# A sequence layer whose states and gates are computed one tile ahead of the projection, with the norm a round later and the input clip at the first product

**Profiler page.** One profiled execution on the slowest core, in us unless ns is written; L12 is line 12 of the kernel. 1 busy time (PEld: TensorE's weight loads), 2 busy tenths in 40 slices (PEclk: granted clock), 3 DMA queues, 4 the chain that ended last, 5 costly groups with the idle time before them and its releaser, 6 DMA issues.

```text
span 2453.0 us, 31321 instructions; the slowest of 8 cores (2431.8 to 2453.0 us)
## 1 busy us (share of the span) xinstructions
PE 2224.4 (91%) x9664; PEld 972.8 (40%) x9664; DVE 1474.0 (60%) x2322; ACT 800.5 (33%) x1028; POOL 496.7 (20%) x409
## 2 busy tenths in 40 slices
PE   4878888887788679999999999998999999999998
PEld 2333333332333224444444444443444444444443
DVE  1655565555565537767667576556666666666564
ACT  1343434343444325545544454440101010101111
POOL 1522442243234100000000000002222121212120
PEclk9987777788887779999999999999999999999999
DMA  9544344444553684664664644574434343343432
GB/s 176 121 142 133 116 119 140 141 131 129 158 173 114 180 171 148 172 169 142 174 160 149 166 135 128 170 255 151 178 129 174 138 163 151 150 161 140 163 137 95
DMA packets 203010, 370.38 MB, mean 151 GB/s; under 512 B 75360, under 2 KB 140896, under 8 KB 194272
## 3 DMA queue, kind: packets, MB, share of 16 engines
q1 hardware_dynamic: 183952, 279.51, 35.7%
q0 software_dynamic: 10192, 55.32, 10.2%
q10 hardware_dynamic: 8704, 33.56, 3.4%
HBM read 220.10 MB, written 155.32 MB: 153 GB/s over the span
## 4 chain that ended last, share of the span: by engine, by line
PE 75%; DVE 6%; SPq 5%; DMA 5%; issue 4%; ACT 4%; POOL 1%; DVEq 0%; ACTq 0%; POOLq 0%
PE ps L233 8%; PE ps L221 6%; PE ps L346 5%; PE ps L332 5%; PE ps L337 5%; PE ps L365 5%; PE ps L360 5%; PE ps L352 5%; PE ps L324 4%; SPq L982 4%; PE ps L295 4%; PE ps L302 4%; PE ps L289 4%; PE ps L307 4%; PE ps L281 4%
## 5 line engine op out<-in xcount | busy, mean ns | idle before, releaser
L221 PE MATMUL ps<-wo,z 128*128 128x512 bf16 x1024 | 275.2, 437 | 64.8 <-DVE r L447 59.6
L900 POOL TENSOR_TENSOR r<-x1l,b2r 128x1024 f32<-128x1024 bf16 x64 | 165.0, 2599 | 764.5 <-DMA x1l<-x1s 583.2
L233 PE MATMUL ps<-xb,wg 128*128 128x512 bf16 x1024 | 272.0, 418 | 16.8 <-DMA wg<-wg_d 9.5
L824 ACT ACTIVATE rsd<-mv,c_eps 128x2 f32<-128x2 f32 x32 | 9.5, 296 | 606.5 <-DVE mv L660 606.5
L221 PEld LDWEIGHTS ps<-wo,z 128*128 128x128 bf16 x1024 | 110.5, 109 | 226.8 <-issue 177.2
L864 POOL TENSOR_TENSOR z<-zt,xd 128x512 bf16<-128x512 f32 x128 | 173.9, 1363 | 120.1 <-DVE zt L489 120.1
L233 PEld LDWEIGHTS ps<-xb,wg 128*128 128x128 bf16 x1024 | 107.2, 105 | 163.5 <-issue 116.9
L289 PE MATMUL ps<-tt,w1w 128*128 128x512 f16 x512 | 134.5, 386 | 31.8 <-ACT sna L787 16.7
L600 DVE TENSOR_TENSOR hqt<-ps,snb 128x512 f16<-128x512 f32 x128 | 88.3, 690 | 123.4 <-PE ps L295 123.4
L858 POOL TENSOR_SCALAR xd<-xb,vec 128x512 f32<-128x512 bf16 x112 | 87.1, 778 | 367.6 <-PE ps L221 350.9
L818 ACT ACTIVATE snc<-ps,b1o 128x512 f32<-128x512 f32 x128 | 87.9, 687 | 223.7 <-PE ps L307 223.7
(11 more groups left out here) (146 smaller groups left out, 3501.8 us busy)
## 6 DMA issues: line engine op xcount, KB each, us to landing
hqs<-hqt SPq DMA_DIRECT2D x128, 512.0 KB, 3.3
hr<-hqs SPq DMA_DIRECT2D x32, 2048.0 KB, 7.9
xt<-xtm SPq DMA_DIRECT2D x64, 512.0 KB, 4.7
out_d<-r ACTq DMA_DIRECT2D x32, 1024.0 KB, 4.0
xb<-xfm POOLq DMA_DIRECT2D x16, 1024.0 KB, 9.9
w1f<-w_d SPq DMA_DIRECT2D x16, 1024.0 KB, 7.0
x1s<-x1st SPq DMA_DIRECT2D x64, 256.0 KB, 2.3
xqs<-t SPq DMA_DIRECT2D x64, 256.0 KB, 2.2
```

The costliest lines, as they stand in the source:

```text
L221: mm = E.matmul(ps[2 + i % 3][:, :], z[:, k, m * 128:(m + 1) * 128], wo[:, k, eh * 512:(eh + 1) * 512], start=(k == 0), stop=(k == DC - 1))
L233: mm = E.matmul(ps[5 + (8 * t + e) % 3][:, :], wg[:, k, e * 128:(e + 1) * 128], x[:, k, :], start=(k == 0), stop=(k == DC - 1))
L900: E.tensor_tensor(out=r2[n % 3][:, blk, :], in0=x1l[:, blk, :], in1=b2r[:], op=ALU.add).then_inc(sem["xi"], 1)
```

**Old kernel.**

| what | value |
|---|---|
| median of 3 runs (lowest, highest) | 2453.1 us (2443.37, 2576.89) |
| profiled execution: its own time / its span | 2454.92 us / 2453.0 us |
| span of the 8 cores, profiled execution | 2431.8 to 2453.0 us |
| granted TensorE clock, mean of the cores | 0.928 to 0.947 |
| busy: PE / DVE / ACT / POOL | 2224.4 / 1474.0 / 800.5 / 496.7 us |

**Reference program.**

```python
# state-space layer
u, gate = split(x @ W_in.T)
b_t  = u @ W_state.T
dt_t = min(softplus(u @ W_dt.T + b_dt), 10)
decay = clip(exp(-dt_t * (softplus(A_log) + 1e-4)), 0, 1)
h = decay * h + (1 - decay) * b_t          # scan over the 4096 tokens
z = (h @ W_C.T) * silu(gate) + x * D
x = layernorm(x + z @ W_out.T)
# quantized feed-forward layer, 1024 -> 4096 -> 1024
q(v, f) = clip(round(v * 2**f), -128, 127) / 2**f
hid = relu(q(q(x, 4) @ q(w1, 6).T + q(b1, 6), 4))
out = q(hid, 4) @ q(w2, 6).T + q(b2, 6)
x = layernorm(x + out)
```

**Patch.** Rounds of the first stage run from t = -1 to 16, with u = t-1 and a = t+1. A round does the dt and b products of tile a, the projection of tile u, and the gate product of tile a beside the state product of tile t, whose states were scanned in the round before; the gates of tile 0 are computed ahead of the weight product `mT`. Gates (`sg`) have twelve buffers, `xb` three, `xd` four, `hb` two. The projection and the state product share three banks of PSUM. The clamp of dt_t is applied ahead of softplus, and (1 - decay) b_t is one instruction with its sign turned back in `hb`. The norm of tile v = t-2 comes in round t. The clip of the quantized rows goes from `t16` in the first stage to `raw` in the second, and there the differences `tt` of passes 1 to 7 go from DVE to POOL, as do the weight differences of the first stage. In the last rounds the projection of tile 14 alternates with the state product of tile 15, the first transposes start in round 14, and the norm of the last tile is done within the second stage, where later transposes start at other blocks. Six instead of nine weight blocks stay on chip.

```diff
-RES = 9
+RES = 6
 FOFF = 1536.0
 EPS = 1e-5
...
-DT_CAP = 20.0
+DT_V = float(np.log(np.expm1(DT_MAX)))
...
         def _(E):
 
+            E.wait_ge(sem["d_xb0"], 16)
+            for e in range(DC):
...
+                for k in range(DC):
+                    mm = E.matmul(ps[5 + e % 3][:, :], wg[:, k, e * 128:(e + 1) * 128], xb[0][:, k, :],
+                                  start=(k == 0), stop=(k == DC - 1))
+                mm.then_inc(sem["g_mm"], 1)
...
-            for t in range(NT + 1):
-                if t < NT:
-                    x = xb[t % 2]
-                    E.wait_ge(sem[f"d_xb{t % 2}"], 16 * (t // 2 + 1))
-                    if t >= 1:
-                        E.wait_ge(sem["ztv"], 8 * t)
+
+
+            for t in range(-1, NT + 1):
+                u, a = t - 1, t + 1
+                if a < NT:
+                    x = xb[a % 3]
+                    E.wait_ge(sem[f"d_xb{a % 3}"], 16 * (a // 3 + 1))
+                    if a >= 1:
+                        E.wait_ge(sem["vm"], a)
+                    for k in range(DC):
+                        mm = E.matmul(ps[1][:, :], mT[:, k, 128:256], x[:, k, :],
+                                      start=(k == 0), stop=(k == DC - 1))
+                    mm.then_inc(sem["dt_mm"], 1)
+                    if a >= 1:
+                        E.wait_ge(sem["cc"], a)
                     for k in range(DC):
                         mm = E.matmul(ps[0][:, :], mT[:, k, 0:128], x[:, k, :],
                                       start=(k == 0), stop=(k == DC - 1))
...
-                                      start=(k == 0), stop=(k == DC - 1))
-                    mm.then_inc(sem["dt_mm"], 1)
-                if t >= 1:
-                    u = t - 1
+                if t == NT - 1:
+
+                    E.wait_ge(sem["zp"], 8 * t)
+                    E.wait_ge(sem["hbv"], t + 1)
+                    for j in range(DC):
+                        if j < 2:
+                            E.wait_ge(sem["ztv"], 8 * u + 6 + 2 * j)
+                        else:
+                            E.wait_ge(sem["ztv"], 8 * t + j - 1)
...
+                            mm = E.matmul(ps[2 + (16 * u + 8 + 2 * j) % 3][:, :],
...
+                        mm.then_inc(sem["wo_mm"], 1)
+                        if j == 0:
+                            E.wait_ge(sem["ztv"], 8 * u + 7)
+                        else:
+                            E.wait_ge(sem["r1v"], 8 * u + j)
+                        E.matmul(ps[2 + (16 * u + 9 + 2 * j) % 3][:, :], wc[:, j * 128:(j + 1) * 128],
+                                 hb[t % 2][:], start=True, stop=True).then_inc(sem["y_mm"], 1)
...
+                        if j >= 3:
+                            E.wait_ge(sem["r1v"], 8 * u + j - 2)
+                        elif u < NT - 1:
+                            E.wait_ge(sem["ztv"], 8 * u + 6 + j)
...
+                        for k in range(DC):
...
+                if 0 <= t < NT - 1:
+                    lag = 3 if t == 0 else 1
+                    for e in range(DC + lag):
+                        if e < DC:
+                            i = 8 * a + e
+                            E.wait_ge(sem["silu"], i - 2)
                             for k in range(DC):
-                                mm = E.matmul(ps[2 + i % 3][:, :], z[:, k, m * 128:(m + 1) * 128],
-                                              wo[:, k, eh * 512:(eh + 1) * 512],
-                                              start=(k == 0), stop=(k == DC - 1))
-                            mm.then_inc(sem["wo_mm"], 1)
...
-                        if e >= 1:
-                            y = e - 1
+                        if e >= lag:
+                            y = e - lag
                             if y == 0:
...
-                            if y >= 2:
-                                E.wait_ge(sem["ztv"], 8 * t + y - 1)
-                            E.matmul(ps[y % 2][:, :], wc[:, y * 128:(y + 1) * 128], hb[:],
...
-            E.wait_ge(sem["ztv"], 8 * NT)
+                            if y >= 3:
+                                E.wait_ge(sem["ztv"], 8 * t + y - 2)
+                            elif t >= 1:
+                                E.wait_ge(sem["r1v"], 8 * u + 6 + y)
+                            E.matmul(ps[2 + (16 * t + y) % 3][:, :], wc[:, y * 128:(y + 1) * 128],
+                                     hb[t % 2][:], start=True, stop=True).then_inc(sem["y_mm"], 1)
...
             for j in range(DC):
                 E.wait_ge(sem["m_mm"], j + 1)
-                E.tensor_copy(out=mT[:, j, :], in_=ps[2 + j % 6][:, 0:256]).then_inc(sem["m_cp"], 1)
+                E.tensor_copy(out=mT[:, j, :], in_=ps[2 + j % 3][:, 0:256]).then_inc(sem["m_cp"], 1)
...
-            for t in range(NT + 2):
...
-                if v >= 0:
-                    b = 4 * v + 2
-                    E.wait_ge(sem["t16v"], b + 1)
-                    E.tensor_scalar(out=t16[b % 2][:], in0=t16[b % 2][:], scalar1=FOFF - 128.0,
-                                    scalar2=FOFF + 127.0, op0=ALU.max, op1=ALU.min).then_inc(sem["cl1"], 1)
-                if t < NT:
-                    E.wait_ge(sem["dt_mm"], t + 1)
-                    E.tensor_scalar(out=e1[:], in0=ps[1][:, :], scalar1=vec[:, 0:1], scalar2=DT_CAP,
+            for t in range(-1, NT + 1):
...
+                    E.wait_ge(sem["dt_mm"], a + 1)
+                    if a >= 1:
+                        E.wait_ge(sem["sp"], a)
+                    E.tensor_scalar(out=e1[:], in0=ps[1][:, :], scalar1=vec[:, 0:1], scalar2=DT_V,
                                     op0=ALU.add, op1=ALU.min).then_inc(sem["vm"], 1)
...
-                if t < NT:
-                    E.wait_ge(sem["sp"], t + 1)
-                    E.tensor_scalar(out=dec[:], in0=dec[:], scalar1=DT_MAX, scalar2=negrate[:, 0:1],
-                                    op0=ALU.min, op1=ALU.mult).then_inc(sem["ld"], 1)
...
-                if t < NT:
-                    E.wait_ge(sem["decv"], t + 1)
-                    E.tensor_scalar(out=cb[:], in0=dec[:], scalar1=-1.0, scalar2=1.0,
-                                    op0=ALU.mult, op1=ALU.add).then_inc(sem["omd"], 1)
...
-                    E.wait_ge(sem["bt_mm"], t + 1)
-                    E.tensor_tensor(out=cb[:], in0=cb[:], in1=ps[0][:, :], op=ALU.mult).then_inc(sem["cc"], 1)
...
+                    if e == 1 and a < NT:
+
+                        E.wait_ge(sem["decv"], a + 1)
+                        E.wait_ge(sem["bt_mm"], a + 1)
+                        E.scalar_tensor_tensor(out=cb[:], in0=dec[:], scalar=1.0, in1=ps[0][:, :],
+                                               op0=ALU.subtract, op1=ALU.mult).then_inc(sem["cc"], 1)
+                    if e == 2 and a < NT:
+                        init = 0.0 if a % (NT // 2) == 0 else h[(a - 1) % 2][:, TA - 1:TA]
+                        E.wait_ge(sem["cc"], a + 1)
+                        E.tensor_tensor_scan(out=h[a % 2][:], data0=dec[:], data1=cb[:], initial=init,
+                                             op0=ALU.mult, op1=ALU.add).then_inc(sem["scan"], 1)
...
+                        E.tensor_scalar(out=hb[a % 2][:], in0=h[a % 2][:], scalar1=-1.0, scalar2=None,
+                                        op0=ALU.mult, op1=ALU.bypass).then_inc(sem["hbv"], 1)
...
+                        if u == NT - 1 and j in (1, 3):
...
+                                E.tensor_scalar(out=raw[0][:, hf, k0:k0 + 4], in0=raw[0][:, hf, k0:k0 + 4],
+                                                scalar1=FOFF - 128.0, scalar2=FOFF + 127.0,
+                                                op0=ALU.max, op1=ALU.min).then_inc(sem["rk"], 1)
+                                E.wait_ge(sem["rk"], qd + 1)
+                                E.tensor_scalar(out=raw[0][:, hf, k0:k0 + 4], in0=raw[0][:, hf, k0:k0 + 4],
+                                                scalar1=FOFF, scalar2=None, op0=ALU.subtract,
+                                                op1=ALU.bypass).then_inc(sem["rq"], 1)
...
-                        if e == 6:
-                            E.wait_ge(sem["w1q"], 2 * g + 2)
-                            E.tensor_tensor(out=wd[:, S1, :], in0=w1h[:, 3, :], in1=wd[:, A22, :],
-                                            op=ALU.add).then_inc(sem["w1d"], 1)
...
+            E.wait_ge(sem["nrate"], 1)
+            for t in range(-2, NT + 1):
+                a, v = t + 1, t - 2
+                for m in range(-1, 4):
+                    if m == 1 and 0 <= a < NT:
+                        E.wait_ge(sem["vm"], a + 1)
+                        E.activation(out=e1[:], in_=e1[:], func=AF.Exp).then_inc(sem["ex"], 1)
+                        E.wait_ge(sem["ex"], a + 1)
+                        if a >= 1:
+                            E.wait_ge(sem["scan"], a)
+                        E.activation(out=dec[:], in_=e1[:], func=AF.Ln, bias=c_one[:]).then_inc(sem["sp"], 1)
+                        E.wait_ge(sem["sp"], a + 1)
```

(133 more changed lines are left out.)

534 lines of the change are left out of this document (240 added, 294 removed).

**Estimate beforehand.** The matrix engine was taken to set the first stage's pace, with two stops a tile and a reduced clock. Gains of 165 us there and 45 at the border, less 10 in the second stage, sum to 200: 2253 us, range 2185 to 2340.

**After the run.** Run time went down by 3.3%.

The changed kernel takes 2366.9 us (median of 5 runs), the kernel before 2443.4 us (median) in the runs beside it. The ratio is 0.967, with a 95% interval of 0.965 to 0.970: 3.3% faster, about 80 us, where 200 were forecast. Single runs of either kernel in which the cores of a die ran at a lower clock are left out of the ratios.

What follows compares the result with a forecast made beforehand.

Steps and rivals of the forecast that it cites:

- The first stage: First stage, 15 tiles: 5 us of idle and 6 us of clock regained a tile, 11 us each, 165 us gained.
- two stops of the matrix engine: First stage, each tile: projection waits for DVE, 4.0 us; next dt and b products wait for last gated product, 3.7 us.
- The second stage: Second stage: clips moved there and slower POOL differences lose 10 us.
- The border of the stages: Between first and second stage: transposes started earlier or later, last norm moved into the second; 45 us back.
- The rival that was named: First stage: shared PSUM banks stall matmuls, clock near 0.5, 65 us a tile, 2700 us; within 2% 0.04, slower 0.03.

**Why the prediction was wrong.**

**Main cause.** The change put the differences `tt` of the second stage, four subtractions a pass of 16 weight blocks, on POOL, and there they delay the vector engine, and through it the matrix engine. That took back 63 to 67 us of what the first stage had gained: with these subtractions back on DVE, and nothing else undone, the changed kernel took 2304.1 us instead of 2366.9 (0.9405 of the kernel before instead of 0.9673), and with them alone put on POOL the kernel before took 2516.8 us instead of 2449.9 (ratio 1.0271).

**The first stage: right.** The forecast was 11 us a round: two stops of the matrix engine removed, worth 5 us of idle time, and 6 us of the clock given back. On the slowest cores a round went from 48.9 to 37.4 us, 11.5 us less. Over twelve rounds idle time fell from 8.2 to 4.2 us a round and matmul time from 40.7 to 33.2 us, as the mean clock rose from 0.81 to 1.00. The split is that core's: core 2 of the kernel before, at a clock of 0.87, had 10.2 us of idle time and 38.1 us of matmul time in a round, and has 3.9 and 33.4 after. The idle time that is left comes in short pieces: 2.1 us for the last z (the gated product that the projection needs) and single microseconds for PSUM banks. How much hangs on that was tried by letting the dt and b products wait for the last z, one wait of 5.1 us a round instead of one of 2.1 and the short ones: idle time grew by about 1 us a round, the mean clock of the twelve rounds fell to between 0.84 and 0.92 by core, and the kernel went to 0.994 of the time before. The first stage as a whole gave 153.6 us, against 165 for 15 rounds: 175.7 up to the dt product of the last tile, of which the last rounds gave 22.1 back, some 17 of them for 80 matmuls that the new order leaves to the end.

**The second stage: the step that failed.** The prediction allowed 10 us for the clips that move there and for POOL's slower differences. Instead passes 1 to 6 of that stage, each over the 16 weight blocks, grew by 67.7 us, from 595.2 to 662.9. The prediction expected POOL not to become the pace because it was busy for 75 of 210 us in the first stage, and has no wait of DVE for POOL in it. There is one: DVE's clamp of 0.69 us took up to 4.35 us when it started while POOL subtracted, and ended 0.55 us behind POOL's instruction, 24 times of 24. That cost DVE 72 us in the second stage. The differences need 4.9 us a pass on DVE (4 x 1.22) and 17.1 us on POOL (4.06 + 4.06 + 4.50 + 4.50), and for those the matrix engine's wait for DVE went from 9.0 to 71.6 us over the stage. The clips are not the cause: with the differences back on DVE and the clips where the change put them, the passes took 100.6 us in the mean, 99.2 before, which is 8.4 us over six passes and within the 10 us allowed. ScalarE, whose weight stores stand behind POOL's subtractions in the changed kernel, is not the cause either: with the differences alone put on POOL it waited 10.2 us for these stores, 7.7 before, and the passes grew by 9.8 us each.

The Trainium skill says this in "SBUF — State Buffer", section "Who interferes with whom": a DVE instruction in a two-port performance mode and a GpSimd instruction share a port pair, and the second to issue blocks until the first has finished, while one with at most one input from SBUF and outside those modes is not touched. The trace agrees with both as far as it goes: the clamps, from SBUF to SBUF in two-byte elements, waited until POOL's instruction was over (up to 4.35 us instead of 0.69), and the additions with one operand in PSUM took their 0.68 us beside it. In which mode an instruction ran no row says.

The kernel before had the sign of it. In its first stage, where POOL is at work, a DVE subtraction of 128x512 two-byte elements took 1.30 us (line 526), each of 16 ending 0.3 us behind a POOL instruction, and in its second stage, where POOL only issues transfers, one of 128x2048 took 1.22 us: a quarter of the elements, and no less time. The prediction read neither row (shortest / median / longest in ns):

```profile
L526 DVE TENSOR_TENSOR w1w<-w1w x9: 1298/1300/1304, 72.7 to 460.4; 128x512 f16<-128x512 f16 x9
L589 DVE TENSOR_TENSOR tt<-raw,tt x7: 1215/1218/1220, 923.5 to 1518.4; 128x2048 f16<-128x2048 f16 x7
```

**The border of the stages: wrong as well.** 45 us were forecast, from transposes started earlier or later and the last norm moved into the second stage. Pass 0 of the second stage fell by 6.9 us, but the last rounds of the first stage have to be counted with it. From the dt product of the last tile to the start of pass 1 it took 209.3 us before and 224.5 after. The changed kernel has 288 matmuls of the first stage left there instead of 208, worth 17 us at 0.214 us each, so about 2 us came back (8 with the differences on DVE, where the stretch took 218.6 us). In that stretch the matrix engine was idle for 41.3 us before and for 52.7 after. The wait for the first `tt` did go, from 15.1 to 1.7 us. In its place stand stops where the projection of tile 14 alternates with the state product of tile 15:

```profile
PE ps L237 <- POOL z L928: 7.6, 1, 7.6
PE ps L246 <- DVE r L481: 6.4, 1, 6.4
```

Pass 0 still has a stop of 9.3 us behind a product store that took 21 us to land, one of 6.6 us for late transposed rows, and one of 6.5 us behind POOL. With four weight blocks loaded later the 9.3 us stop went and pass 0 fell by only 2.8 us, with no gain in the second stage; with six instead of nine blocks kept, the kernel before was 0.5% slower. No run took these stops away, so what the border would give without them is open. With the differences back on DVE the kernel is at 2304.1 us, 51 above the forecast of 2253, and most of that is the border.

**The rival that was named** had the matrix engine stop at each group for the PSUM banks that projection and state product share, at half the clock. Such stops are there, 24 of 1.1 us in the first stage, and the clock stayed at 0.99 to 1.00. The rival did not come true.

The sum, by the two profiled executions: first stage -153.6, pass 0 -6.9, passes 1 to 6 +67.7, the last pass +0.9, third stage +1.7, together -90.2 us, the difference of the two spans.

**What to carry to other kernels.**

Before work goes from the vector engine to GpSimd because the latter is idle, look at what the vector engine does at that moment. Here its two-byte clamps from SBUF to SBUF waited for each GpSimd subtraction to end, so that moving 28 subtractions of 1.22 us off it saved 34 us of its time and cost 72. A row in which an operation takes longer than its size explains, and only where the other engine is at work, shows it ahead of time. And a stop of the matrix engine can cost more than its length: one wait of 5.1 us a round in place of shorter ones added about 1 us of idle time and, through the clock, 2 to 5 us of matmul time. So split or shorten long stops before going after the many short ones.

**What the runs showed of the hardware that was not expected.**

DVE did not slow down in proportion beside POOL: its clamps of `hqt` ended 0.55 us after POOL's instruction did, whether they had started 0.56 us or 4.17 us into it, which is the look of an exclusive hold and not of a shared bandwidth.

With one stop a round put back, the same core in the same loop had its busy stretches at a clock of 0.81 for some eight rounds and then at 1.00, and cores 0 to 3 stood at 0.90 while 6 and 7 stood at 0.80 in the window 190 to 400 us. Short stops alone do not keep the clock up: with four weight blocks loaded later, the first stage of the changed kernel, not touched by that, ran at 0.81 on core 0 from 89 to 255 us and at 0.99 after. The kernel before has the same spread in its first stage (0.78 to 0.90 by core, 190 to 400 us), equal to within 0.01 in pairs of cores (0 and 1, 2 and 3, and so on). No run here shows what sets it.

Moving the weight transfers from POOL to SyncE made ScalarE's wait for them longer, from 35.0 us in 9 waits to 94.8 in 31. That the store then stands behind the product stores in one queue was not tried apart.
